# A two-layer graph network on one core: the second layer's gather, segment maximum and sum as one stage over seven runs of edges, and the sorts' matmuls ordered by height

**Profiler page.** How to read it: one execution, slowest core, us unless ns; L and a number is a source line. 1 busy time by engine, 2 the same in 40 slices (tenths; PEclk the granted TensorE clock), 3 DMA queues, 4 the chain that set the end, 5 groups by cost and what they waited for, 6 DMA issues and landing times. The chain is left out here.

```text
span 4355.1 us, 72413 instructions
## 1 busy us (share of the span) xinstructions
PE 3034.2 (70%) x19772; PEld 2006.8 (46%) x19773; DVE 2140.8 (49%) x6222; ACT 1098.8 (25%) x2852; POOL 1523.2 (35%) x1489
## 2 busy tenths in 40 slices
PE   0527888984699999987755553677776355555797
PEld 0414555553466666644434422566665222233333
DVE  1933555554465666556666755111111677775201
ACT  0006333333333333323310000111110055554321
POOL 2000577771256666640000000477776133331000
PEclk9998555555555555555555555555555688887998
DMA  8710000000211111114414410222224011111000
GB/s 128 209 57 0 10 13 14 14 14 10 88 38 37 38 38 37 37 40 108 110 47 125 129 44 0 45 58 59 58 58 48 6 34 34 34 34 41 0 0 7
DMA packets 141780, 207.35 MB, mean 48 GB/s; under 512 B 49934, under 2 KB 86687, under 8 KB 141500
## 3 DMA queue, kind: packets, MB, share of 16 engines
q0 software_dynamic: 52608, 91.35, 10.2%
q1 hardware_dynamic: 89148, 115.73, 9.6%
HBM read 113.98 MB, written 96.15 MB: 48 GB/s over the span
## 5 line engine op out<-in xcount | busy, mean ns | idle before, releaser
L676 POOL DMA_INDIRECT by_src<-payS,RS_row x464 | 469.6, 1012 | 464.9 <-issue 276.9
L1296 POOL DMA_INDIRECT g_g<-table,g_idx x464 | 441.9, 952 | 380.2 <-DVE g_oh L1352 238.6
L2071 POOL DMA_INDIRECT by_dst<-payD,RD_row x416 | 402.4, 967 | 295.3 <-DVE RD_row L255 190.7
L1419 PE MATMUL a_ps<-a_val,a_oh 128*64 128x260 f32 x1856 | 296.6, 474 | 216.4 <-DVE a_val L1480 216.0
L1332 PE MATMUL g_psR<-ertab,g_ohT 64*128 x928 | 216.6, 360 | 166.6 <-DVE lg L1369 161.1
L1419 PEld LDWEIGHTS a_ps<-a_val,a_oh 128*64 128x64 f32 x1856 | 152.0, 164 | 360.8 <-issue 326.0
L1461 POOL TENSOR_TENSOR a_val<-a_rows,lg 128x520 f32<-128x520 f32 x117 | 167.0, 1427 | 430.4 <-DMA a_rows<-by_dst_h 218.8
L1332 PEld LDWEIGHTS g_psR<-ertab,g_ohT 64*128 64x128 f32 x928 | 206.3, 325 | 212.6 <-issue 212.6
L1367 DVE TENSOR_TENSOR g_sum<-g_g,g_psR 128x32 f32<-128x32 f32 x116 | 21.7, 187 | 469.9 <-DMA g_g<-table,g_idx 469.9
L1444 ACT ACTIVATE a_val<-a_rows,a_ezA 128x65 f32<-128x65 f32 x936 | 237.4, 337 | 13.8 <-DMA a_rows<-by_dst_h 3.0
L1325 PE MATMUL g_psT<-ident,g_oh 128*64 128x128 f32 x928 | 228.1, 428 | 15.3 <-DVE g_oh L1352 15.3
(11 more groups left out here) (420 smaller groups left out, 6894.6 us busy)
## 6 DMA issues: line engine op xcount, KB each, us to landing
l_rows<-by_src SPq DMA_DIRECT2D x118, 260.0 KB, 2.7
a_rows<-by_src SPq DMA_DIRECT2D x118, 260.0 KB, 2.7
by_src<-unset POOLq DMA_DIRECT2D x8, 3770.0 KB, 62.0
a_rows<-by_dst_h SPq DMA_DIRECT2D x117, 146.0 KB, 2.2
by_dst_h<-g_g SPq DMA_DIRECT2D x116, 146.0 KB, 1.8
by_dst<-unset POOLq DMA_DIRECT2D x8, 986.0 KB, 24.8
sd<-by_dst SPq DMA_DIRECT2D x1, 7888.0 KB, 21.6
by_src<-payS,RS_row POOLq DMA_INDIRECT x464, 2.3
```

The lines of the kernel that those rows point to most:

```text
L676: nc.gpsimd.indirect_dma_start(out=E.ss_rows, out_offset=bass.IndirectOffsetOnAxis(ap=R.row[:, par, j:j + 1], axis=0), in_=pay[:, par, j, ...
L1296: nc.gpsimd.indirect_dma_start(out=g[:, par, j, :], out_offset=None, in_=E.table1, in_offset=bass.IndirectOffsetOnAxis(ap=idx[:, par, j:j ...
L1419: last = nc.tensor.matmul(psA[par][j][q * B:(q + 1) * B], oh[:, par, j], val[:, par, j, 4 * q:4 * q + 4], start=True, stop=True)
L2071: nc.gpsimd.indirect_dma_start(out=E.sd_rows, out_offset=bass.IndirectOffsetOnAxis(ap=R.row[:, par, j:j + 1], axis=0), in_=pay[:, par, j, ...
```

**Starting point.**

| what | value |
|---|---|
| time before, median of 3 runs | 4357.48 us (4353.55 to 4403.26) |
| the profiled execution's own time | 4356.78 us |
| its span in the trace | 4355.1 us |
| PE, share of the span | 70% |
| DVE, share of the span | 49% |
| ACT, share of the span | 25% |
| POOL, share of the span | 35% |
| L1296 POOL indirect gather, 464 of them | 441.9 us, mean 952 ns |
| L1480 DVE product of rows and weights, 117 | 145.0 us, mean 1239 ns |
| L1486 DVE sum into `acc1`, 464 | 196.0 us, mean 422 ns |
| L1444 ACT product of rows and weights, 936 | 237.4 us |

**Reference program.**

```python
feat = (x @ fc_w.T).reshape(n, nh, dh)             # 8 heads of 64
el = jnp.einsum('nhd,hd->nh', feat, attn_l)
er = jnp.einsum('nhd,hd->nh', feat, attn_r)
e = jax.nn.leaky_relu(el[src] + er[dst], 0.2)
emax = jax.ops.segment_max(e, dst, num_segments=n)
ez = jnp.exp(e - emax[dst])
denom = jax.ops.segment_sum(ez, dst, num_segments=n)
alpha = ez / denom[dst]
rst = jax.ops.segment_sum(alpha[:, :, None] * feat[src], dst, num_segments=n)
```

**Modification.** The three stages become one, `phase_layer1`. The tiles are cut into seven runs of 8, 20, 20, 20, 20, 20 and 8 groups. For each run the rows are gathered into one of two SBUF buffers and stay there; the logits, the maximum within the run and the weights follow; the maximum and the key at the run's end are carried to the next run, and the one block of `acc1` that straddles a border is scaled by a factor. The sums of a run are spread over the logits of the next run, with the last five of them set between the steps of the next run's maximum. All of it is unrolled by a static plan. ScalarE makes heads 4 to 7 of each tile and VectorE heads 0 to 3; before, VectorE had two tiles of four, GpSimd one and ScalarE one. The looked-up table is stored as three bf16 parts, and its product with the one-hot is three bf16 matmuls in place of one of f32. In the sorts and look-ups, matmuls of 128 rows are grouped ahead of those of 64, one broadcast matmul takes the place of four in `psE`, and a matmul that only cleared `psL` is gone.

```diff
 def rank_tensor_same(nc, pe, E, R, it, par):
+    nc.tensor.matmul(R.psE[:, :, :], E.identb[:, :], bc(E.notafter[:, None, :], [P, G, P]), start=True, stop=False)
     for j in range(G):
-        nc.tensor.matmul(R.psE[:, j, :], R.ohT[:, par, j, :], R.ohT[:, par, j, :], start=True, stop=False)
-        last = nc.tensor.matmul(R.psE[:, j, :], E.identb[:, :], E.notafter[:, :], start=False, stop=True)
+        last = nc.tensor.matmul(R.psE[:, j, :], R.ohT[:, par, j, :], R.ohT[:, par, j, :], start=False, stop=(j == G - 1))
...
-    nc.tensor.matmul(R.psL[:, :, :], R.zero[0:1, 0:P], R.zero[0:1, :], start=True, stop=False)
...
-def look_up(nc, out, ohT, A, C, b):
-    nc.tensor.matmul(out, ohT, A[:, bass.ds(b, 1), :], start=True, stop=False)
-    return nc.tensor.matmul(out, ohT[0:B], C[:, bass.ds(b, 1), :], start=False, stop=True)
+def look_up(nc, out, ohT, A, C, blocks):
+    for j, b in enumerate(blocks):
+        nc.tensor.matmul(out[:, j], ohT[:, j], A[:, bass.ds(b, 1), :], start=(j == 0), stop=False)
+    for j, b in enumerate(blocks):
+        last = nc.tensor.matmul(out[:, j], ohT[0:B, j], C[:, bass.ds(b, 1), :], start=False, stop=(j == G - 1))
+    return last
...
+CHUNKS = (8, 20, 20, 20, 20, 20, 8)
+HELD = 5
+RING = 8
+def layer1_plan():
+    plan, g0 = [], 0
+    sums = []
+    for c, ng in enumerate(CHUNKS):
+        held = sums[max(0, len(sums) - HELD):]
+        free = sums[:len(sums) - len(held)]
+        taken = 0
+        for i in range(ng):
+            if i == 0:
+                plan.append(("near", c, g0))
+            if i + 1 < ng:
+                plan.append(("near", c, g0 + i + 1))
+            while taken < len(free) and taken * ng < (i + 1) * len(free) - (ng if i < 2 else 0):
+                plan.append(("sum", c - 1, free[taken]))
+                taken += 1
+            plan.append(("logit", c, g0 + i))
+        for g in free[taken:]:
+            plan.append(("sum", c - 1, g))
+        held = list(held)
+        for part in ("turn", "scan", "ends", "carry", "spread", "max", "exp", "factor"):
+            plan.append((part, c, g0))
+            if held and part in ("turn", "ends", "spread", "exp", "factor"):
+                plan.append(("sum", c - 1, held.pop(0)))
...
             def _(pool):
+                for c in range(len(CHUNKS)):
+                    if c >= 2:
+                        pool.wait_ge(s_sum, G * first[c - 1])
+                    for g in range(first[c], first[c + 1]):
+                        if g >= RING:
+                            pool.wait_ge(s_lg, g - RING + 1)
+                        u, sl = at(c, g)
                         for j in range(G):
                             nc.gpsimd.indirect_dma_start(
+                                out=rows[:, u, sl.start + j, :], out_offset=None, in_=E.table1,
+                                in_offset=bass.IndirectOffsetOnAxis(ap=E.srcI[:, G * g + j:G * g + j + 1], axis=0)
+                            ).then_inc(s_g[g % RING], 16)
...
             def _(pe):
+                    if what == "near":
                         for j in range(G):
+                            last = nc.tensor.matmul(psT[:, j], oh[:, u, sl.start + j], E.ident[:, :], start=True, stop=True)
+                    elif what == "logit":
                         for j in range(G):
+                            for k in range(3):
+                                last = nc.tensor.matmul(psR[:, H * j:H * j + H], ohT[:, g % 2, j],
+                                                        E.ertab[:, bass.ds(v[j], 1), k, :],
+                                                        start=(j == 0 and k == 0), stop=(j == G - 1 and k == 2))
+                    elif what == "sum":
+                        for j in range(G):
+                            if g >= 1:
+                                pe.wait_ge(s_acc, G * (g - 1) + j + 1)
+                            for q in (0, 1):
+                                last = nc.tensor.matmul(psA[j][q * B:(q + 1) * B], oh[:, u, sl.start + j],
+                                                        val[:, g % 2, j, 4 * q:4 * q + 4], start=True, stop=True)
...
             def _(act):
+                    elif what == "sum":
+                        for j in range(G):
+                            for h in range(HD, H):
+                                last = nc.scalar.activation(val[:, g % 2, j, h], rows[:, u, sl.start + j, 0:V], ACT.Copy,
+                                                            scale=lg[:, u, sl.start + j, h:h + 1])
...
             def _(dve):
+                    elif what == "sum":
+                        nc.vector.tensor_tensor(val[:, g % 2, :, 0:HD], bc(rows[:, u, sl, None, 0:V], [P, G, HD, V]),
+                                                bc(lg[:, u, sl, 0:HD, None], [P, G, HD, V]), ALU.mult).then_inc(s_val, 1)
+                        if g >= 1:
+                            flush(g - 1)
+                    elif what == "scan":
+                        for h in range(H):
+                            nc.vector.tensor_tensor_scan(up[0:Q, h], Rup[0:Q], X[0:Q, h], -FAR, ALU.add, ALU.max)
+                            last = nc.vector.tensor_tensor_scan(down[0:Q, h, ::-1], Rdown[0:Q, ::-1], X[0:Q, h, ::-1],
+                                                                -FAR, ALU.add, ALU.max)
...
```

More of the change, by code:

```diff
@@ L1 @@
+import itertools
 from contextlib import ExitStack
@@ L188, in rank_tensor_look @@
     pe.wait_ge(R.look_free, upto(it, par))
-    nc.tensor.matmul(R.psL[:, :, :], R.zero[0:1, 0:P], R.zero[0:1, :], start=True, stop=False)
     for j in range(G):
-        nc.tensor.matmul(R.psL[:, j, :], R.ohT[:, par, j, :], R.T[:, par, 0, :], start=False, stop=False)
+        nc.tensor.matmul(R.psL[:, j, :], R.ohT[:, par, j, :], R.T[:, par, 0, :], start=(j == 0), stop=False)
         nc.tensor.matmul(R.psL[:, j, :], R.ohT[:, par, j, :], R.T[:, par, 1, :], start=False, stop=False)
@@ L608, in _ @@
                         pe.sem_inc(s_taken, 1)
[L609 to L612, removed]
+                        look_up(nc, psKV, ohDT[:, par], E.kvA, E.kvC, blocks[par * G:par * G + G]).then_inc(s_kv, 1)
                         rank_tensor_look_tile(nc, pe, R, it, par)
@@ L647, in _ @@
                 with dve.Fori(0, n) as it:
-                    link.loop(3, it, 2 * RANK_LINKS)
+                    link.loop(2, it, 2 * RANK_LINKS)
                     for par in (0, 1):
@@ L751, in _ @@
                         pe.sem_inc(s_taken, 1)
[L752 to L755, removed]
+                        look_up(nc, psQ[par], ohT[:, par], E.qA, E.qC, blocks[u * G:u * G + G]).then_inc(s_q, 1)
             @block.scalar
@@ L1074, in phase_nodes1 @@
         hTs = tmp("hTs", [B, CW])
+        er = tmp("er", [B, NB, H1])
         psS = pst("psS", [B, CW])
@@ L1260, in _, with phase_layer1 @@
                     nc.vector.tensor_copy(h1[:, bass.ds(c * NC, NC), B + 1:], psE[:, :, 0:H1])
-                    nc.vector.tensor_copy(E.ertab[:, bass.ds(c * NC, NC), :], psE[:, :, H1:]).then_inc(s_Ec, 1)
+                    nc.vector.tensor_copy(er[:, bass.ds(c * NC, NC), :], psE[:, :, H1:]).then_inc(s_Ec, 1)
                 dve.wait_ge(s_Ec, n + 1)
+                link(nc.vector.tensor_copy(E.ertab[:, :, 0], er[:, :, :]))
+                for k in (1, 2):
+                    link(nc.vector.tensor_tensor(er[:, :, :], er[:, :, :], E.ertab[:, :, k - 1], ALU.subtract))
+                    link(nc.vector.tensor_copy(E.ertab[:, :, k], er[:, :, :]))
                 dve.sem_inc(s_h, 1)
-def phase_gather1(nc, E, sem):
-    NT, H, W = E.NT, 8, E.W1R
+CHUNKS = (8, 20, 20, 20, 20, 20, 8)
[24 more added lines that the diff above has]
+                plan.append(("sum", c - 1, held.pop(0)))
+        for g in held:
+            plan.append(("sum", c - 1, g))
+        sums = list(range(g0, g0 + ng))
+        g0 += ng
+    for g in sums:
+        plan.append(("sum", len(CHUNKS) - 1, g))
+    return plan
+def phase_layer1(nc, E, sem):
+    NT, H, W, V = E.NT, 8, E.W1R, B + 1
+    n = NT // G
+    first = list(itertools.accumulate((0,) + CHUNKS))
+    assert first[-1] == n
+    CT = G * max(CHUNKS)
+    HD = 4
+    plan = layer1_plan()
     with ExitStack() as st:
@@ L1271, in tmp @@
             return st.enter_context(nc.sbuf_tensor("g1_" + name, shape, dt))
[L1273 to L1276, removed]
+        rows = tmp("rows", [P, 2, CT, W])
+        lg = tmp("lg", [P, 2, CT, H])
+        oh = tmp("oh", [P, 2, CT, B])
+        ohT = tmp("ohT", [B, 2, G, P], BF16)
         sum_ = tmp("sum", [P, G, H])
-        psT = banks(nc, st, "g1_psT", [B, G, P])
-        psR = banks(nc, st, "g1_psR", [P, G, H])
@@ L1280, in phase_gather1 @@
[L1280 to L1285, removed]
+        val = tmp("val", [P, 2, G, H, V])
+        X = tmp("X", [CT, H, P])
+        up = tmp("up", [CT, H, P])
+        down = tmp("down", [CT, H, P])
@@ new lines, in phase_layer1 @@
+        K = tmp("K", [CT, P])
+        Rup = tmp("Rup", [CT, P])
```

(176 more changed lines are left out.)

200 lines of the change are left out of this document (76 added, 124 removed).

**After the run.** New time over old: 0.969, so faster.

After the change the kernel takes 4219.23 us (median of four runs, 4213.19 to 4270.46), before it 4356.70 us: a ratio of 0.969, 95% interval 0.959 to 0.979. That is 137 us off where 445 were forecast.

A forecast was written before the change was run, and what follows sets the result against it. The prediction took the merged stage as bound by four overlapping engines near 5 us a group, plus maxima and filling, and the sort by source by GpSimd's scatters: 4357 - 270 - 150 - 25 = 3912 us, range 3770 to 4040.

The forecast's parts named there:

- All four come near 5 us a group, so I count 5.5 us: New second-layer stage: GpSimd, VectorE, ScalarE and TensorE each need near 5 us a group; 5.5 us counted for 116 groups.
- the 640 that I had: New second-layer stage: 116 groups at 5.5 us each give 640 us, before the maxima and filling.
- The seven maxima: New second-layer stage: each repeats a chain of short steps, 35 to 40 us with held sums, 265 us in all.
- filling and the last sums: New second-layer stage: 50 us added to the groups and the maxima.
- the 270 us that it was to lose: Second layer: the merged stage takes 955 us in place of three stages' 1225 us, 270 less.
- Its strongest way out: New stage's engines serialize to 7.5 us a group: layer 1190 us; sort also held, near 4320 us; within 2% 0.03, slower 0.02.
- GpSimd standing still: New stage: GpSimd's issues for run c wait for run c-2's sums, so stand still during most of a maximum; unpriced.
- The sorts: Sort by source: grouped matmuls save TensorE some 1.6 us a group, scatters need 5.1 us; 150 us off. By destination: nothing.
- the 1.3 us that I took instead: Sort by source: saving counted for each of 116 groups, giving 150 us off.
- The sort by destination: Sort by destination: issues as many scatters a group, so no gain was given to it.
- The first layer's look-ups: First layer's look-ups: 25 us off.

**Why the prediction was wrong.**

The forecast was 3912 us (3770 to 4040) from 4357 before; the kernel takes 4219. The main cause of that outcome is a closed loop of waits in the new stage: a step that makes one group's logits and another's sum takes 10.3 us while each engine has only 4 to 5 us of work in it. So the one new stage took 1249 us where the three old ones took 1223, and all that came off came from the sorts and look-ups.

**The step that failed: "All four come near 5 us a group, so I count 5.5 us", all four being the engines.** I added busy time by engine and took the largest with a margin, as if the four overlapped. In the trace of the kernel after, the look-up (0.45 us), VectorE's logits and one-hot (0.8), the transposes (1.09), ScalarE's copy of them (0.59), ScalarE's values (3.93) and the sum's matmuls (3.34) follow one another, and the next look-up stands behind those matmuls in TensorE's queue. Nothing in the data asks for that: the values of a sum need neither the next one-hot nor its copy. ScalarE's program has the copy first, so the values wait for it. With the values put first the step fell to 6.5 us and 250 us came off the kernel, which then took 0.910 of the time before. The Trainium skill, on the page "TensorE: Matmul & The Clock Gate", section "Step-by-step: what each phase is for", says that only TensorE reorders, and of its work only the weight loads; the trace agrees, with 5.88 us of idle on ScalarE ahead of the copy while the values behind it could have started.

**The term that was mis-sized with it.** I counted 110 us for the logits of a run of 20 groups; with fifteen sums in them they took 166 to 173 us, mostly steps of 10.3 us with a sum and 3.2 us without one. Over all seven runs the logits took 874 us, first to last of each, against the 640 that I had: 234 us more.

**The seven maxima** were counted at 265 us, 35 to 40 each with the held sums; in the trace they took 313 us, those between two long runs 49 to 50 each: 48 us more. With the maximum left out 150 us came off the kernel: it has a price, but one that my sum held in the main, and the logits of a run took 166 to 171 us without it too. The two terms make 282 us of the stage's miss of 296, the 270 us that it was to lose and the 26 that it gained; filling and the last sums, 62 us where I had 50, make 12 more.

**What the forecast named and gave little weight.** Its strongest way out was that the four engines, chained in order within a group, serialize to 7.5 us a group. That is what happened: 874 us for 116 groups are 7.5 us, 10.3 for the steps with a sum and 3.2 for those without. That the average came out at just 7.5 is luck, for the forecast had no such mix. What failed was the chance: the order of the steps stood in the diff, and following it once around would have given the loop.

**GpSimd standing still** through a maximum was seen rightly and left without a price. In the kernel after it cost little, because the logits were slower than the gather and waited for its rows only 27 us in all. With ScalarE's values put first and VectorE's one-hot made a step earlier, the logits took 105 to 109 us a run, as long as the gather of its rows, but what held them was still the loop, now through VectorE's product and additions, 6.3 us a step with a sum. With these made one sum earlier as well the gather did bind: VectorE waited for rows 75 times, 199 us in all, where it had waited 12 times, 53 us. And with no sum kept back for the maximum on top of that, GpSimd's waits for the run before last fell from 474 us in the kernel after to 56 and the kernel to 0.872 of the time before.

**The sorts were right.** Forecast 150 us, measured 153, and with the sorts' and look-ups' changes alone on the old kernel 167 us came off. That the size is so close is partly luck: 6.7 less 5.1 us a group would have been 186 us, and for the 1.3 us that I took instead I gave no reason; the sort now takes 5.3 us a group, not 5.1. The mechanism holds: matmuls of 128 and 64 rows in turn started 0.22 us apart, sorted by height four take about 0.6 us, and the sort by source then goes at its scatters' pace, 0.98 + 0.30 us each. Reordering the very same matmuls, with none dropped, gave 166 us. The Trainium skill, on the page "TensorEngine Tiling (Array Packing)", section "Key Properties", says that a change of tiling mode drains TensorE. The trace fits this, 0.22 us a matmul against 0.61/4, if matmuls of 64 rows count as another mode than those of 128, which no run here shows. The sort by destination got nothing, as forecast: from first to last scatter it took 532 us before and 535 after. The first layer's look-ups gave 13 us where I had 25; what held the rest wasn't tried.

**What to carry to other kernels.**

When stages are merged, don't sum busy time by engine: write one step's operations in each engine's program order and follow the waits once around, for the length of that loop is the step. An operation that feeds the next group belongs behind the operations that finish this one, on every engine separately; one shared plan for all engines is convenient and closes loops. Mend such loops one by one and look again, as the next limit (here VectorE's additions, then the gather standing still, then GpSimd's own issues) decides whether a mend pays, and one mend can cost until the next is made: VectorE's part of a sum made one sum earlier cost 46 us while sums were still held back for the maximum, and was worth 159 us once none was.

**What the runs showed of the hardware.**

In the kernel after the sum's 16 matmul passes took 3.34 us, behind 4.56 us in which TensorE stood idle, at a granted clock of 0.57, so mostly at the lower of its two levels, 1.2 GHz. In the best kernel of the experiments (ScalarE's values first, VectorE's one-hot and its part of the sums earlier, no sum held back) they took 1.98 us, behind 0.94 us of idle, at 1.00, the upper level of 2.4 GHz. First the kernel after, the matmuls and the stretch that they fill, then the best one:

```profile
2924.46 3.34 PE L1407 MATMUL g_psA<-g_val,g_oh 128*64 128x260 f32 x16 [4.56 <-ACT g_val L1469]
2924.46:2927.75 3.29, 3.29 (x17) 1.92 (x18) 0.00 (x0) 0.00 (x0) 0.00 (x0) 0.57 0.00 0
```

```profile
2964.65 1.98 PE L1407 MATMUL g_psA<-g_val,g_oh 128*64 128x260 f32 x16 [0.94 <-issue]
2964.65:2966.60 1.95, 1.95 (x18) 1.28 (x19) 1.42 (x4) 1.95 (x9) 1.65 (x2) 1.00 0.09 23
```

Over the whole stage these matmuls were busy 366.0 us in the one and 256.2 us in the other. So the same matmuls were slower inside the loop, behind its waits, than out of it, which I had not counted.
